# All four v tiles of group 0 in the opening of an eight-core attention kernel

## The chip, the cores and the metric

One Trainium2 chip, eight of its cores, one launch. Each core computes 8 of the 64 graphs and needs nothing from the others. The metric is the device time of one execution in microseconds, set by the slowest core; the median of several runs is given.

## The reference, cut to what matters

x has 64 graphs of 128 rows by 512, adj is a 0/1 matrix of 128 by 128 for each graph. All is float32.

```python
h = relu(layernorm(x))
edge = ln1(attn(q(h), k(h), v(h), adj.T) + h)           # layer 0
node = ln2(attn(q2(h), ek(edge), ev(edge), adj) + h)    # layer 1
out  = x + ln3(node + w2(gelu(w1(node))))               # 512 -> 2048 -> 512
```

Attention has 8 heads of 64 and a masked softmax. q, k, v, q2, ek and ev are 512 by 512 matrices with a bias.

## The kernel before

**Tiles.** The 8 graphs of a core are two groups of four (`GROUPS`, `GB`). A projection of a group is four output tiles of 128 by 512, one bank of PSUM each. A float32 product is made as three products of its high and low parts (`w_hi`, `w_lo`, `hT_hi`, `hT_lo`), so a tile has 4 quarters of the weight (k = 0 to 3) by 3 matmuls, 12 in all, and is run in two halves of 6 (`half_tile`). A v or ev tile belongs to one graph: graph m of the group stands as the stationary operand and the weight quarter moves. A q, k, q2 or ek tile belongs to one block of 128 output columns and has all four graphs as the moving operand. `half_tile` uses the two banks of `ps_tile` in turn, by the tile's number `n % 2`, and before a new tile waits for the eviction of tile n - 2. q, k, q2 and ek tiles are evicted by ScalarE, v and ev tiles by VectorE, each with its bias; both count into `s_evac[n % 2]`.

**Opening.** SyncE loads the first four graphs, then the weights in the order of `W_ORDER` (v in four quarters, the others whole) through three staging buffers; a buffer is loaded again when all low parts of its former weight are made. VectorE makes the statistics of each graph, GpSimd the factors (`norm_factors`), ScalarE the normalised relu (`relu_x`), TensorE the transposes of each graph in four pieces (`turn`, L976), ScalarE the high part of the result (`turn_hi`, L696), VectorE the low part (`turn_lo`, L832). Between, VectorE and GpSimd split the four quarters of v. TensorE starts with `WARM_UPS` = 12 identity products (L1023), waits for each graph's relu and turns it, and then runs `FIRST_TILES`: v of graph 0, four q tiles, four k tiles. ScalarE evicts them in this order and splits the weights of k after the first q tile and those of q2 after the fourth. VectorE evicts v of graph 0 once the bias has landed.

**Layer 0.** Eight units (graph b, heads of one parity). Scores of two units are made at once (L1046); then, for each unit, VectorE adds the mask, takes the peak and subtracts it (L887, L890, L892), ScalarE takes exp (L764), TensorE transposes (`pt`, L1055), ScalarE evicts (L753), TensorE multiplies by the values (`av`, L1068), VectorE divides (`norm`, L900, L906) and GpSimd adds h (`add_h`, L646). The `pt` and `av` of a unit are run behind the next unit's shift. After two units a graph's row goes through statistics (VectorE), `ln_row` (GpSimd) and `apply` (ScalarE, L772), and is turned. One list of steps, made by `attention_steps`, gives every engine its order; each engine takes from it the steps that are its own. In it the halves of the remaining projection tiles are put between the steps of TensorE: `L0_TILES` names the tiles (v of graphs 1 to 3 and the four q2 tiles), `L0_HALVES` how many halves stand in each unit, and what is left runs in the bridge to layer 1 with `BRIDGE_TILES`. In layer 0 of group 0 ScalarE and GpSimd also split the weights ek and ev (`LATE_PIECES`): the high parts (`piece_hi`) in units 0 to 3, the low parts (`piece_lo`, GpSimd, L615) in units 1 to 4, two a unit. GpSimd has there besides the mask of layer 1 (unit 2), the factors of two graphs of group 1 (units 2 and 4) and the `ln_row` steps.

**Behind it.** The bridge, layer 1, the same for group 1, and the feed-forward part, with TensorE busy in nearly all of it. The two values banks `ps_av` are first written by the identity products and then by `av` of unit 0.

Of the kernel before, what the change touches and what calls it, by code (L numbers as in the profile page):

```python
# [26 lines left out]
ACT = mybir.ActivationFunctionType  # L27
# [36 lines left out]
WARM_UPS = 12  # L64
# [4 lines left out]
L0_TILES = (("v", 1), ("q2", 0), ("v", 2), ("q2", 1), ("v", 3), ("q2", 2), ("q2", 3))  # L69
BRIDGE_TILES = (("ev", 0), ("ev", 1), ("ev", 2), ("ek", 0), ("ek", 1), ("ek", 2), ("ek", 3), ("ev", 3))  # L70
FIRST_TILES = (("v", 0),) + tuple(("q", m) for m in range(KT)) + tuple(("k", m) for m in range(KT))
TILES = ([(w, 0, m) for w, m in FIRST_TILES]
         + [(w, 0, m) for w, m in L0_TILES + BRIDGE_TILES] + [(w, 1, m) for w, m in FIRST_TILES]
         + [(w, 1, m) for w, m in L0_TILES + BRIDGE_TILES]
# [4 lines left out]
L0_HALVES = (2, 1, 2, 1, 2, 1, 2, 1)  # L79
# [6 lines left out]
def attention_steps(g):  # L86
# [38 lines left out]
    for u in range(UNITS):  # L125
# [3 lines left out]
        if u == 0:  # L129
            tiles(L0_TILES)  # L130
# [36 lines left out]
        half(L0_HALVES[v] if layer == 0 else 2 if last else L1_HALVES[v])  # L167
# [169 lines left out]
def build(nc, x, adj_by_layer, w, cols, bias_rows, n2, w1, w2, ffn_cols, ffn_rows, out):  # L337
# [10 lines left out]
    with ctx:  # L348
# [88 lines left out]
        ps_down = ps_scores + ps_av  # L437

# [244 lines left out]
        def _(act):  # L683
# [33 lines left out]
            def evac(n):  # L717
                kind, g, m = TILES[n]
                if kind in ("v", "ev"):
                    return  # L720
                act.wait_ge(s_tile, n + 1)
                if kind == "up":
                    if m == 3:
                        act.wait_ge(s_turn_lo[("n2", 0)], GB)
                    dst, bias = early_up[m], bias_up[:, m:m + 1]
                else:
                    dst = {"q": proj_q, "k": proj_k, "q2": proj_q2, "ek": proj_ek}[kind][:, m, :]
                    bias = col[:, COL[kind], m:m + 1]
                nc.scalar.activation(dst, ps_tile[n % 2][:, :], ACT.Identity, bias=bias).then_inc(s_evac[n % 2], 1)  # L729
# [14 lines left out]
            for n in range(len(FIRST_TILES)):  # L744
                evac(n)
                if n in (1, 4):
                    for k in range(KT):
                        split_hi(2 if n == 1 else 3, k)
# [61 lines left out]
        def _(dve):  # L810
# [36 lines left out]
            def evac(n):  # L847
                kind, _, b = TILES[n]
                if kind not in ("v", "ev"):
                    return  # L850
                dve.wait_ge(s_tile, n + 1)
                if (kind, b) == ("ev", 0):
                    dve.wait_ge(s_bias_ev, 16)
                dst = (val_v if kind == "v" else val_ev)[:, b, :, 0:HD]
                nc.vector.tensor_tensor(dst, ps_tile[n % 2][:, :].rearrange("p (h d) -> p h d", h=H),
                                        bias_row[kind][:, :].rearrange("p (h d) -> p h d", h=H),
                                        ALU.add).then_inc(s_evac[n % 2], 1)
# [4 lines left out]
            split_first(0)  # L862
            split_first(1)
            turn_lo("h", 0, 0)
            split_first(2)
            turn_lo("h", 0, 1)
# [3 lines left out]
            for i, k in LO_BY["dve"][KT:]:  # L870
                split_lo(i, k)
                if (i, k) == (1, 1):
                    dve.wait_ge(s_const, 32)
                    evac(TILE_NO[("v", 0, 0)])
# [97 lines left out]
        def _(pe):  # L972
# [6 lines left out]
            def half_tile(n, part):  # L979
# [3 lines left out]
                if part == 0 and n >= 2:  # L983
# [3 lines left out]
                    if before == "up" and f >= EARLY_UPS:  # L987
                        pe.wait_ge(s_gelu, f + 1)
                    else:
                        pe.wait_ge(s_evac[n % 2], n // 2)  # L990
# [20 lines left out]

            def down(f, b, start, stop):
# [8 lines left out]

            for _ in range(WARM_UPS):
                nc.tensor.matmul(ps_av[0][:, 0:P], ident[:, :], ident[:, :], start=True, stop=True)  # L1023
# [3 lines left out]
            for n in range(len(FIRST_TILES)):  # L1027
                half_tile(n, 0)
                half_tile(n, 1)
# [138 lines left out]
```

## Time and profile before

| | us |
|---|---|
| median of 3 runs | 415.55 (415.03 to 416.06) |
| the profiled execution, its own time | 414.85 |
| span of its slowest core, core 6 | 412.7 |
| spans of the eight cores | 408.7 to 412.7 |
| TensorE busy | 394.9 (96%) |
| VectorE, ScalarE, GpSimd busy | 242.8, 171.9, 124.7 |

The span goes from the first to the last instruction of a core; the time of the execution holds 2.15 us more. Engines in the rows are PE (TensorE matmul), PEld (its weight load), DVE (VectorE), ACT (ScalarE), POOL (GpSimd) and SPq (SyncE's queue). Idle time in square brackets is that of the engine just before the instruction, with what ended it. A buffer is shown by its name without number, and matmul pieces overlap in the pipeline, so the distance of two starts is what one costs.

### The profile page before, as it was taken

What the parts mean: (1) busy time and instruction counts of PE and PEld (TensorE: products, weight loads), DVE (VectorE), ACT (ScalarE), POOL (GpSimd) and SP (SyncE); (2) the same over time, 40 slices, a digit from 0 to 9 for tenths busy, and PEclk for the clock granted to TensorE, in tenths of its full rate; (3) what the DMA queues carried; (4) which work ended last, traced back from release to release, by engine and by line L of the source; (5) the groups of instructions that cost most, each with busy time, mean ns of one, the idle gap of its engine ahead of it and who ended that gap; (6) DMA issues with size and microseconds to landing.
All of it is one profiled execution on the core that took longest, in us unless ns stands there. A gap on an engine that the chain in (4) does not pass through costs nothing.

```text
span 412.7 us, 5810 instructions; the slowest of 8 cores (408.7 to 412.7 us)
## 1 busy us (share of the span) xinstructions
PE 394.9 (96%) x2104; PEld 328.8 (80%) x2104; DVE 242.8 (59%) x417; ACT 171.9 (42%) x306; POOL 124.7 (30%) x169
## 2 busy tenths in 40 slices
PE   6799997999999999999999999999999999999993
PEld 5687886888888888887888888788888888888872
DVE  4622776652546669976457875763872856512165
ACT  3543557644245556865735666522421011111110
POOL 4510496222032225221001232003950119800015
PEclk9699998999999999999999999999999999999998
DMA  7996000030002324261112423325100013000002
GB/s 198 230 258 231 2 26 29 25 103 0 0 2 65 115 78 128 78 172 60 51 51 59 128 72 78 106 73 161 68 2 0 28 51 127 2 0 0 2 0 102
DMA packets 18315, 30.54 MB, mean 74 GB/s; under 512 B 2032, under 2 KB 4080, under 8 KB 18288
## 3 DMA queue, kind: packets, MB, share of 16 engines
q1 hardware_dynamic: 18288, 30.18, 24.8%
q8 instruction: 17, 0.28, 0.3%
q14 instruction: 10, 0.08, 0.1%
HBM read 27.03 MB, written 3.15 MB: 73 GB/s over the span
## 4 chain that ended last, share of the span: by engine, by line
PE 77%; DMA 7%; DVE 5%; POOL 4%; ACT 3%; issue 2%; SPq 1%; POOLq 0%; DVEq 0%
PE bank L1007 43%; PE bank L1016 20%; PE bank L1068 5%; DMA proj_q<-in_w_q 4%; PE bank L1046 4%; PE bank L1055 3%; DMA proj_ek<-in_w_q 3%; PE bank L976 2%; DVE prob L892 1%; ACT row L772 1%; DVE peak L890 1%; DMA x_row<-in_ffn_w 1%; DVE prob L887 1%; POOL ln_row L604 1%; POOL w_ev_lo L615 1%
## 5 line engine op out<-in xcount | busy, mean ns | idle before, releaser
L646 POOL TENSOR_TENSOR row<-row,h_row 128x256 f32<-128x256 f32 x32 | 23.9, 746 | 97.5 <-DVE row L906 97.4
L799 ACT ACTIVATE proj_k<-bank,bias_up 128x512 f32<-128x512 f32 x24 | 16.5, 688 | 82.0 <-PE bank L1007 82.0
L1007 PE MATMUL bank<-hT_hi,w_q_hi 128*128 128x512 f32 x96 | 39.4, 411 | 0.0
L932 DVE CAST act_hi<-proj_k 128x512 fp32r<-128x512 f32 x24 | 16.7, 695 | 37.8 <-PE bank L1016 37.4
L1007 PE MATMUL bank<-hT_hi,w_q_lo 128*128 128x512 f32 x96 | 37.7, 392 | 0.0
L1007 PE MATMUL bank<-hT_lo,w_q_hi 128*128 128x512 f32 x96 | 37.4, 390 | 0.0
L764 ACT ACTIVATE prob<-prob 128x512 f32<-128x512 f32 x32 | 20.1, 628 | 33.4 <-DVE prob L892 33.4
L753 ACT ACTIVATE probT<-bank 128x512 f32<-128x512 f32 x32 | 19.0, 595 | 21.8 <-PE bank L1055 21.8
L887 DVE TENSOR_TENSOR prob<-bank,mask 128x512 f32<-128x512 f32 x32 | 21.9, 685 | 10.3 <-PE bank L1046 10.3
L672 POOL TENSOR_SCALAR var_out<-mv_out 128x1 f32<-128x1 f32 x8 | 5.1, 634 | 73.6 <-DVE mv_out L952 73.6
L892 DVE TENSOR_TENSOR prob<-prob,peak 128x512 f32<-128x512 f32 x32 | 23.6, 736 | 1.1
L1055 PE MATMUL bank<-ident,prob 128*128 128x128 f32 x128 | 20.2, 280 | 2.9 <-ACT prob L764 2.7
L934 DVE TENSOR_TENSOR act_lo<-proj_k,act_hi 128x512 fp32r<-128x512 f32 x24 | 22.4, 934 | 0.8
L890 DVE TENSOR_REDUCE peak<-prob 128x4 f32<-128x512 f32 x32 | 22.0, 686 | 1.1
L900 DVE RECIPROCAL recip<-bank 128x4 f32<-128x4 f32 x32 | 5.5, 173 | 27.0 <-PE bank L1068 24.2
L1007 PEld LDWEIGHTS bank<-hT_hi,w_q_lo 128*128 128x128 f32 x96 | 18.0, 188 | 4.1
L1007 PEld LDWEIGHTS bank<-hT_lo,w_q_hi 128*128 128x128 f32 x96 | 18.1, 189 | 3.2
L1007 PEld LDWEIGHTS bank<-hT_hi,w_q_hi 128*128 128x128 f32 x96 | 18.1, 188 | 3.2
L1007 PE MATMUL bank<-hT_hi,w_k_hi 128*128 128x512 f32 x48 | 19.5, 407 | 0.5 <-ACT proj_k L729 0.5
L1055 PEld LDWEIGHTS bank<-ident,prob 128*128 128x128 f32 x128 | 14.3, 144 | 5.8 <-ACT prob L764 3.7
L1007 PE MATMUL bank<-hT_hi,w_k_lo 128*128 128x512 f32 x48 | 18.8, 391 | 0.0
L1007 PE MATMUL bank<-hT_lo,w_k_hi 128*128 128x512 f32 x48 | 18.7, 390 | 0.0
(192 smaller groups left out, 1071.1 us busy)
## 6 DMA issues: line engine op xcount, KB each, us to landing
x_row<-in_ffn_w SPq DMA_DIRECT2D x32, 256.0 KB, 2.6
h_row<-in_x SPq DMA_DIRECT2D x18, 256.0 KB, 2.7
val_v<-in_x SPq DMA_DIRECT2D x8, 256.0 KB, 3.3
x_row<-in_x SPq DMA_DIRECT2D x6, 256.0 KB, 3.8
proj_q<-in_w_v SPq DMA_DIRECT2D x4, 256.0 KB, 6.4
proj_ek<-in_w_q SPq DMA_DIRECT2D x1, 1024.0 KB, 11.1
val_ev<-in_w_k SPq DMA_DIRECT2D x1, 1024.0 KB, 15.3
proj_q<-in_w_q SPq DMA_DIRECT2D x1, 1024.0 KB, 17.2
```

The source lines that it names most:

```text
L646: nc.gpsimd.tensor_tensor(dst, dst, parity_heads(h_row[b % 2][:, :], par), ALU.add).then_inc(s_add, 1)
L753: nc.scalar.activation(probT[:, :], ps_probT[:, :], ACT.Copy).then_inc(s_pt_evac, 1)
L764: nc.scalar.activation(prob[unit % 2][:, :], prob[unit % 2][:, :], ACT.Exp, scale=SCALE).then_inc(s_exp, 1)
L887: nc.vector.tensor_tensor(dst, src, mask[layer][:, v // 2, :].unsqueeze(1).broadcast_to([P, HU, P]), ALU.add).then_inc(s_masked, 1)
L890: nc.vector.tensor_reduce(peak[:, unit % 2, :], dst, AX.X, ALU.max).then_inc(s_peak, 1)
L892: nc.vector.tensor_tensor(dst, dst, peak[:, unit % 2, :].unsqueeze(2).broadcast_to([P, HU, P]), ALU.subtract).then_inc(s_shift, 1)
L932: nc.vector.tensor_copy(hi, act_f(f)).then_inc(s_act_hi, 1)
L934: nc.vector.tensor_tensor(lo, act_f(f), hi.bitcast(F32), ALU.subtract).then_inc(s_act, 1)
L1007: last = nc.tensor.matmul(ps_tile[n % 2][:, :], lhsT, rhs, start=(k == 0 and i == 0), stop=(k == KT - 1 and i == 2))
L1016: mm = nc.tensor.matmul(ps_down[b][:, :], a[:, b * P:(b + 1) * P], c[t], start=(start and i == 0), stop=(stop and i == 2))
L1055: last = nc.tensor.transpose(ps_probT[:, j * P:(j + 1) * P], prob[unit % 2][:, j * P:(j + 1) * P], ident[:, :])
L1068: last = nc.tensor.matmul(ps_av[par][:, j * HV:(j + 1) * HV], probT[:, j * P:(j + 1) * P], (val_ev if layer else val_v)[:, b, 2 * j + par, ...
```

## The change

Group 0 gets tile lists of its own. The opening has all four v tiles and then q and k (`OPEN_TILES`). The v tiles are not run one after the other but by weight quarters: `OPEN_UNITS` lists (graph, quarter) in an order that follows the arrival of graphs and quarters, and each v tile has a bank of its own, the two tile banks and the two values banks (`tile_bank`). Two of these units stand between the transposes of graph 2 and those of graph 3, the others behind. There are 14 identity products at the start instead of 12, and 4 more after the transposes of graph 0 and after those of graph 1. VectorE evicts the four v tiles in a row where it evicted one, and makes the low part of graph 1 before it splits the third quarter of v instead of after. In layer 0 of group 0 the tiles are the four of q2 alone, with 6 halves in the units instead of 12; 2 halves are left to the bridge as before. Group 1 keeps its lists.

```diff
-WARM_UPS = 12
+WARM_UPS = 14
+WARM_BETWEEN = 4
-L0_TILES = (("v", 1), ("q2", 0), ("v", 2), ("q2", 1), ("v", 3), ("q2", 2), ("q2", 3))
+L0_TILES = ((("q2", 0), ("q2", 1), ("q2", 2), ("q2", 3)),
+            (("v", 1), ("q2", 0), ("v", 2), ("q2", 1), ("v", 3), ("q2", 2), ("q2", 3)))
...
-TILES = ([(w, 0, m) for w, m in FIRST_TILES]
-         + [(w, 0, m) for w, m in L0_TILES + BRIDGE_TILES] + [(w, 1, m) for w, m in FIRST_TILES]
-         + [(w, 1, m) for w, m in L0_TILES + BRIDGE_TILES]
+OPEN_TILES = tuple(("v", b) for b in range(GB)) + FIRST_TILES[1:]
+OPEN_UNITS = ((0, 0), (0, 1), None, (1, 0), (1, 1), (0, 2), (1, 2), (2, 0), (2, 1), (2, 2), (0, 3), (1, 3), (2, 3),
+              (3, 0), (3, 1), (3, 2), (3, 3))
+TILES = ([(w, 0, m) for w, m in OPEN_TILES]
+         + [(w, 0, m) for w, m in L0_TILES[0] + BRIDGE_TILES] + [(w, 1, m) for w, m in FIRST_TILES]
+         + [(w, 1, m) for w, m in L0_TILES[1] + BRIDGE_TILES]
...
-L0_HALVES = (2, 1, 2, 1, 2, 1, 2, 1)
+L0_HALVES = ((1, 1, 1, 0, 1, 1, 0, 1), (2, 1, 2, 1, 2, 1, 2, 1))
...
+        def tile_bank(n):
+            return (ps_tile + ps_av)[n] if n < GB else ps_tile[n % 2]
...
-            for n in range(len(FIRST_TILES)):
+            for n in range(len(OPEN_TILES)):
                 evac(n)
-                if n in (1, 4):
+                if n in (GB, GB + 3):
                     for k in range(KT):
-                        split_hi(2 if n == 1 else 3, k)
+                        split_hi(2 if n == GB else 3, k)
...
             split_first(1)
-            turn_lo("h", 0, 0)
+            turn_lo("h", 0, 1)
             split_first(2)
-            turn_lo("h", 0, 1)
...
-                    evac(TILE_NO[("v", 0, 0)])
+                    for b in range(GB):
+                        evac(TILE_NO[("v", 0, b)])
...
+                    if n in (GB, GB + 1):
+                        pe.wait_ge(s_evac[n % 2], 1)
+                    elif before == "up" and f >= EARLY_UPS:
-                    if before == "up" and f >= EARLY_UPS:
...
+            def open_units(units):
+                for b, k in units:
+                    pe.wait_ge(s_turn_lo[("h", 0)], b + 1)
+                    wait_lo(pe, 0, k)
+                    for i, (a, c) in enumerate(((0, 0), (0, 1), (1, 0))):
+                        last = nc.tensor.matmul(tile_bank(b)[:, :], hT[a][:, k, b * P:(b + 1) * P], (w_hi, w_lo)[c]["v"][:, k, :],
+                                                start=(k == 0 and i == 0), stop=(k == KT - 1 and i == 2))
+                    if k == KT - 1:
+                        last.then_inc(s_tile, 1)
...
-            for _ in range(WARM_UPS):
-                nc.tensor.matmul(ps_av[0][:, 0:P], ident[:, :], ident[:, :], start=True, stop=True)
+            def warm(count):
+                for _ in range(count):
+                    nc.tensor.matmul(ps_av[0][:, 0:P], ident[:, :], ident[:, :], start=True, stop=True)
+            warm(WARM_UPS)
             for b in range(GB):
                 pe.wait_ge(s_relu, b + 1)
                 turn(("h", 0), b, (x_row if b < 2 else h_row)[b % 2])
-            for n in range(len(FIRST_TILES)):
+                if b < GB - 2:
+                    warm(WARM_BETWEEN)
+                elif b == GB - 2:
+                    open_units(OPEN_UNITS[:OPEN_UNITS.index(None)])
+            open_units(OPEN_UNITS[OPEN_UNITS.index(None) + 1:])
+            for n in range(GB, len(OPEN_TILES)):
                 half_tile(n, 0)
                 half_tile(n, 1)
```

The line `turn_lo("h", 0, 0)` stands behind `split_first(1)` in both.

## Rows read from the trace of the kernel before

**Rows 1.** The page, busy time of each engine, core 6.

```profile
PE 394.9 (96%) x2104; PEld 328.8 (80%) x2104; DVE 242.8 (59%) x417; ACT 171.9 (42%) x306; POOL 124.7 (30%) x169
```

**Rows 2.** The spans of the cores.

```profile
core 0: 410.9 us, clock 0.989
core 6: 412.7 us, clock 0.984
```

**Rows 3.** Timeline, TensorE, opening: start us, duration us, instruction, [idle before].

```profile
1.55 5.39 PE L1023 MATMUL bank<-ident 128*128 128x128 f32 x24 [1.55 <-POOL ident L590]
...
7.60 0.66 PE L976 MATMUL bank<-ident,x_row 128*128 128x128 f32 x4 [0.66 <-ACT x_row L686]
...
8.99 0.66 PE L976 MATMUL bank<-ident,x_row 128*128 128x128 f32 x4 [0.74 <-ACT x_row L686]
...
11.04 1.11 PE L976 MATMUL bank<-ident,h_row 128*128 128x128 f32 x4 [1.39 <-ACT h_row L686]
...
13.51 1.11 PE L976 MATMUL bank<-ident,h_row 128*128 128x128 f32 x4 [1.35 <-ACT h_row L686]
...
14.27 0.77 PE L1007 MATMUL bank<-w_v_hi,hT_hi 128*128 128x512 f32 x1
...
18.36 0.40 PE L1007 MATMUL bank<-hT_hi,w_q_hi 128*128 128x512 f32 x1
...
29.26 0.39 PE L1007 MATMUL bank<-hT_hi,w_k_hi 128*128 128x512 f32 x1
```

**Rows 4.** Windows of 1 us: each engine's busy time, granted clock, DMA share, GB/s.

```profile
10.00:11.00 1.00, 0.00 (x0) 0.00 (x0) 0.97 (x3) 0.83 (x2) 0.84 (x3) 0.56 0.75 127
...
16.00:17.00 1.00, 1.00 (x4) 0.71 (x4) 0.77 (x2) 1.00 (x3) 0.00 (x0) 0.52 0.71 51
17.00:18.00 1.00, 1.00 (x6) 0.82 (x5) 0.52 (x1) 0.76 (x2) 0.68 (x1) 1.00 1.22 242
...
65.00:66.00 1.00, 1.00 (x3) 0.76 (x3) 0.85 (x4) 1.00 (x2) 0.83 (x3) 0.50 0.00 0
```

**Rows 5.** Timeline, ScalarE and VectorE in the opening.

```profile
10.89 0.58 ACT L696 ACTIVATE hT_hi<-bank 128x512 fp32r<-128x512 f32 x1
...
13.36 0.58 ACT L696 ACTIVATE hT_hi<-bank 128x512 fp32r<-128x512 f32 x1
...
15.29 0.69 DVE L832 TENSOR_TENSOR hT_lo<-bank,hT_hi 128x512 fp32r<-128x512 f32 x1
...
19.07 0.69 DVE L855 TENSOR_TENSOR val_v<-bank,bias_v 128x512 f32<-128x512 f32 x1 [1.54 <-DMA bias_v<-in_n2e_v_b]
```

**Rows 6.** Timeline, TensorE at the end of the opening.

```profile
35.37 0.50 PE L1007 MATMUL bank<-hT_hi,w_k_hi 128*128 128x512 f32 x1 [0.50 <-ACT proj_k L729]
...
41.07 1.56 PE L1046 MATMUL bank<-proj_k,proj_q 64*128 64x128 f32 x16
```

**Rows 7.** Timeline, unit 0 of layer 0.

```profile
44.62 0.63 ACT L764 ACTIVATE prob<-prob 128x512 f32<-128x512 f32 x1 [2.05 <-DVE prob L892]
...
45.44 0.60 PE L1055 MATMUL bank<-ident,prob 128*128 128x128 f32 x4
...
45.85 2.53 POOL L615 TENSOR_TENSOR w_ek_lo<-proj_ek,w_ek_hi 128x512 fp32r<-128x512 f32 x2 [16.95 <-ACT w_ek_hi L715]
...
49.55 0.73 POOL L646 TENSOR_TENSOR row<-row,h_row 128x256 f32<-128x256 f32 x1 [1.18 <-DVE row L906]
```

**Rows 8.** Timeline, GpSimd's queue to the transposes of unit 4.

```profile
50.24 3.00 POOL L615 TENSOR_TENSOR w_ek_lo<-proj_ek,w_ek_hi 128x512 fp32r<-128x512 f32 x2
53.33 1.93 POOL L596 TENSOR_SCALAR mask<-mask 128x512 f32<-128x512 f32 x1
...
61.24 0.67 POOL L606 TENSOR_SCALAR ln_row<-mv_row,ln_row 128x1 f32<-128x1 f32 x1 [0.18 <-POOL ln_row L604]
...
64.03 0.66 PE L1055 MATMUL bank<-ident,prob 128*128 128x128 f32 x4 [2.09 <-ACT prob L764]
```

**Rows 9.** Timeline, exp and transposes of unit 6.

```profile
72.67 0.62 ACT L764 ACTIVATE prob<-prob 128x512 f32<-128x512 f32 x1
...
74.16 0.61 PE L1055 MATMUL bank<-ident,prob 128*128 128x128 f32 x4
```

More of the change, by code:

```diff
@@ L129, in attention_steps @@
         if u == 0:
-            tiles(L0_TILES)
+            tiles(L0_TILES[g])
         if u == LAYER_UNITS:
@@ L166, in attention_steps @@
             out.append(("ln_x", (u - 2) // 2))
-        half(L0_HALVES[v] if layer == 0 else 2 if last else L1_HALVES[v])
+        half(L0_HALVES[g][v] if layer == 0 else 2 if last else L1_HALVES[v])
         if first and layer == 0 and v < 5:
@@ L728, in evac @@
                     bias = col[:, COL[kind], m:m + 1]
-                nc.scalar.activation(dst, ps_tile[n % 2][:, :], ACT.Identity, bias=bias).then_inc(s_evac[n % 2], 1)
+                nc.scalar.activation(dst, tile_bank(n)[:, :], ACT.Identity, bias=bias).then_inc(s_evac[n % 2], 1)
             def keep():
@@ L854, in evac @@
                 dst = (val_v if kind == "v" else val_ev)[:, b, :, 0:HD]
-                nc.vector.tensor_tensor(dst, ps_tile[n % 2][:, :].rearrange("p (h d) -> p h d", h=H),
+                nc.vector.tensor_tensor(dst, tile_bank(n)[:, :].rearrange("p (h d) -> p h d", h=H),
                                         bias_row[kind][:, :].rearrange("p (h d) -> p h d", h=H),
@@ L862, in _ @@
             split_first(0)
+            turn_lo("h", 0, 0)
             split_first(1)
-            turn_lo("h", 0, 0)
+            turn_lo("h", 0, 1)
             split_first(2)
-            turn_lo("h", 0, 1)
             turn_lo("h", 0, 2)
```

## The prediction

> **What bounds the kernel now.** I read the page first. TensorE is busy for 394.9 us of a span of 412.7 us [rows 1], so what can be won is idle time of TensorE and time at the lower of its two clocks, and what can be lost is new idle time. Then the cores: the slowest has 412.7 us, core 0 for one 410.9 us [rows 2], so no single core is far from the others. Then I followed TensorE through the opening (up to the first scores at 41.07) and through layer 0 of group 0, since the change moves work from the second to the first.
>
> In the opening [rows 3] the reader sees the transposes of the four graphs (L976) stand apart, at 7.60, 8.99, 11.04 and 13.51, each behind its relu on ScalarE. The clock falls in this stretch: the granted clock is 0.56 from 10 to 11 us, 0.52 from 16 to 17 and 1.00 after it [rows 4]; that is 1.2 GHz from about 10 to 17 us and 2.4 GHz on either side. The first v tile, 12 matmuls, runs from 14.27 to 18.36, 4.09 us. From 18.36 to 29.26 the 48 matmuls of the q tiles take 10.90 us, 0.227 us each [rows 3], 2.72 us a tile, 1.36 us a half. From there TensorE has no gap but one of 0.50 us [rows 6]: the opening after 14.27 is bound by TensorE's own work.
>
> In layer 0 each pair of units has scores, then per unit DVE's shift, ScalarE's exp, four transposes (L1055), values (L1068), and halves of projection tiles as filling. The filling looks as if it set the pace, but one wait says otherwise: the transposes of unit 4 come at 64.03 after 2.09 us of idle, released by exp [rows 8]. That exp stands on ScalarE behind the apply of graph 0, which waits for GpSimd's norm factor (61.24, done 61.91). GpSimd has no room before it: from add_h of unit 0 at 49.55 [rows 7] it goes on with two low pieces (3.00 us), the mask (1.93 us), factors, add_h, two more pieces, and that factor [rows 8]. So the first five units are bound by GpSimd's queue, and TensorE's filling there is only cover.
>
> **The opening.** Removed from its gaps: nothing. Added: 36 matmuls of v1 to v3, 36 x 0.227 = 8.17 us at the higher clock, 14 instead of 12 identity products, and two lots of 4.
> - Identity products: 12 took 5.39 us [rows 3], 0.45 us each; at double the clock 0.22. Two more end at 6.94 + 0.45 to 0.90 = 7.4 to 7.8 against the first transposes at 7.60; four between take 0.9 to 1.8 us. At 0.9 they fit between transposes that stand 1.4 and 2.0 us apart. At 1.8 the later transposes slip, but ScalarE takes the banks only at 10.89 and 13.36 [rows 5], behind its relus, so at most 0.4 us reaches the fourth. I take 0, with 0.4 as the upper end.
> - Transposes of graph 2 are still released at 11.04; (0,0) and (0,1), 6 matmuls, 1.36 us, fit before graph 3 at 13.51. This is work in a gap.
> - Graph 3's transposes take 0.44 us at the higher clock, to 13.95. Then 42 matmuls: 42 x 0.227 = 9.53, to 23.48. Their inputs are there: the last low part of h is 15.29 + 0.69 [rows 5] and graph 3's units come last; swapping turn_lo of graph 1 with the third v weight costs DVE nothing, since both are needed only after 13.95.
> - q starts at 23.48 instead of 18.36. Eight tiles, 96 x 0.227 = 21.79, and 0.04 to the scores: 45.31. The stall of 0.50 and the slower restart behind it (0.37) go: ScalarE's split of q2 waited then for its weights and held the eviction of a k tile; it now starts 5 us later, with the weights landed. So the first scores move from 41.07 to 45.31: **+4.24 us**. Bounds: no lower than 4.1 (42 matmuls after 13.9 are fixed), and if the clock stays low to 17 us as before, 4 matmuls instead of about 13 are done by then and the six before graph 3 take 2.6 us: about +6.3.
> - Edits at no cost. DVE evicts four v tiles in a row after the v bias (19.07 [rows 5]); behind its wait, now up to 23.5, stand the low parts of k, needed only by the k tiles at 34.4. q0 and q1 take the two tile banks again, with the evictions of v0 and v1 due by about 21; v2 and v3 use the value banks, empty until layer 0. The low parts of k end 5 us later, and with them SP's issue of the ev weights and, queued behind it, the loads of h and x for layer 0. These have layer 0's own delay as cover, and ev pieces are split only from unit 2 on; without that cover each us would count in full.
>
> **Layer 0.** Six of twelve filling halves leave, 8.17 us, and three evictions of DVE. I walk it from the first scores (before at 41.07), in us after it.
> - Unit 0: exp ends at 4.2 (44.62 + 0.63) [rows 7]. Filling is one half, to 2.9, so TensorE now idles 1.3 us and the transposes come at 4.2 instead of 4.4. GpSimd's first two pieces start at 4.8 (45.85) and take 2.53 as before. add_h of unit 0 came at 8.48 (49.55); DVE now starts the shift of unit 1 without an eviction before it, one half less is ahead of the values, and add_h comes at 7.55. Hard bound: the pieces end at 7.35, so no more than 1.13 us can be won here. I take 0.93.
> - From there GpSimd's queue is unchanged up to the factor at 61.24, so the transposes of unit 4 come 0.93 us earlier, at 22.96 - 0.93 = 22.03, though four halves (5.45 us) before them are gone. The idle time before them grows from 2.1 to about 4.4 us, with 3 us more in the units before, the 1.3 of unit 0 among them.
> - Units 4 to 6: two more halves go. exp of unit 6 ends at 31.60 + 0.62 = 32.22 before (72.67) and the transposes that wait for it came at 33.09 (74.16) [rows 9]. Now they follow exp at once. exp itself hangs on unit 4 by DVE's shifts, GpSimd's last pieces and factors and the load of h, all shifted by 0.93: 31.3. So the transposes come at 31.35: **1.74 us** won. After them one half, values, turn, one half as before.
>
> **Sum**: +4.24 - 1.74 = +2.5 us. The rest of the program is the same, TensorE-bound, and simply starts later. The profiled execution had 414.85 us beside a span of 412.7; the median of the runs is 415.55. So 417.35 by the profile's own time and **418.0** by the median.
>
> The Trainium skill (GPSIMD Engine Reference, 1. Specifications) says that GpSimd shares SBUF interfaces with VectorE and contends with VectorE instructions that read two SBUF inputs. The trace agrees: two such pieces took 2.53 us in one place and 3.00 in another [rows 7, 8]. With fewer instructions on VectorE the queue could by that rule shorten by up to 0.5 us, and the time would be 417.5.
>
> **Rivals.**
> 1. Layer 0 absorbs all: faster. If what I call GpSimd's queue is in truth paced by TensorE, the 8.17 us that leave are won in full: 4.24 - 8.17 = -3.9, so 411.6. It is no slower than before from the point where the transposes of unit 4 come 2.5 us earlier than I have them, at 19.5 after the scores, or the later units give as much. For it: all TensorE work that leaves was on a chain at 96% busy. Against it: the 2.09 us wait that already stands there. 0.16. That the units overlap better than my walk, and half of the gap closes, gives 416: 0.10.
> 2. The opening stays at 1.2 GHz. For it: it is what rows 4 show now, and there are still gaps of about 0.6 us before graphs 2 and 3. Against it: the clock fell after gaps of 0.66, 0.74 and 1.39 us [rows 3], and identity products now stand in the last two. 417.95 + 2.1 = 420.1. 0.14.
> 3. The new gap of 1.3 us in unit 0, and those of units 2 and 3, let the clock fall while add_h still hangs on TensorE; then the 0.93 is gone and more: about 419.1. From 65 to 66 the granted clock is 0.50 [rows 4], after 2.09 us of idle, so longer idle does cost here. 0.08.
>
> My forecast has the other 0.52. The Trainium skill (TensorE: Matmul & The Clock Gate, What's actually happening) says "the default state is throttled, and activity releases the throttle"; by that rule the filled gaps keep the opening high, as in my sum, and the emptied ones of layer 0 turn it low, as in rival 3.
>
> **How the numbers follow.** The forecast's own cases run from 416.9 (bound of 1.13 in unit 0, less contention, the clock high after unit 4) to 418.9. With rivals 2 and 3 and half of rival 1 the range is 414.0 to 420.6. A measurement tells about 0.3%, 1.25 us, from no change. Faster: rival 1, 0.16. Same: the half-closed gap and the lower edge of the forecast, 0.18. Slower: 0.66.
>
> **What would show it.** Right: v matmuls end and q begins near 23.5, first scores near 45.3, with granted clock 1.00 from 10 to 17 us; no 0.50 us stall among the k tiles; transposes of unit 4 22.0 us after the first scores with an idle time of over 4 us before them, released by exp; those of unit 6 near 31.4. Wrong: unit 4 within 20 us of the scores (rival 1), a clock near 0.5 in the opening (rival 2), or add_h of unit 0 later than 8.5 after the scores (rival 3). A slower stage behind layer 0, from loads that now come late, would make the whole sum wrong.

## The result, and the profile after

The changed kernel takes 421.12 us (median of 4 runs, 419.54 to 422.54) against 415.81 of the kernel before, measured beside it: a ratio of 1.0136, 95% interval 1.011 to 1.0162. It is slower, as forecast, but by 5.3 us and not by 2.5, and it lies above the range, whose upper end was 420.6. The profiled execution took 419.54 us (before: 414.85); its slowest core has a span of 417.4 us. Three executions of 450 us and more, in which the cores of one die showed a lower clock than the others, are left out of the times below.

The page of the kernel after, busy time, and its spans (answer to rows 1 and 2):

```profile
PE 396.6 (95%) x2124; PEld 329.9 (79%) x2124; DVE 242.9 (58%) x417; ACT 172.5 (41%) x306; POOL 123.3 (30%) x169
```

```profile
core 0: 415.3 us, clock 0.993
...
core 5: 417.4 us, clock 0.989
```

TensorE is busy for 1.7 us more in a span that is 4.7 us longer: most of the loss is idle time. These are the slowest cores of the two profiled executions, core 6 before and core 5 after.

On core 5 the opening went as forecast. The timeline of TensorE on core 5, start and duration (answers to [rows 3] and [rows 6]):

```profile
9.85 0.64 PE L986 MATMUL bank<-ident,h_row 128*128 128x128 f32 x4
...
11.49 0.50 PE L1030 MATMUL bank<-w_v_hi,hT_hi 128*128 128x512 f32 x1 [0.99 <-DVE hT_lo L841]
...
13.41 0.60 PE L986 MATMUL bank<-ident,h_row 128*128 128x128 f32 x4
...
23.42 0.39 PE L1019 MATMUL bank<-hT_hi,w_q_hi 128*128 128x512 f32 x1
...
45.27 1.56 PE L1077 MATMUL bank<-proj_k,proj_q 64*128 64x128 f32 x16
```

The first two v units stand before the transposes of graph 3, the first of them after a wait of 0.99 us for the low part of graph 0; q begins at 23.42 (forecast 23.48), the scores at 45.27 (forecast 45.31), and no k tile waits. The clock, by windows (answer to [rows 4]; the third number from the right is the granted clock):

```profile
10.00:11.00 1.00, 0.49 (x5) 0.25 (x3) 0.97 (x3) 0.27 (x1) 0.92 (x2) 1.00 1.07 324
...
16.00:17.00 1.00, 1.00 (x6) 0.84 (x5) 0.91 (x2) 1.00 (x3) 0.00 (x0) 1.00 1.05 289
...
65.00:70.00 5.00, 2.81 (x9) 2.43 (x10) 2.21 (x7) 3.91 (x6) 4.66 (x8) 0.66 0.02 7
...
75.00:80.00 5.00, 4.18 (x19) 3.45 (x19) 4.39 (x10) 3.68 (x6) 0.94 (x2) 0.68 0.21 52
```

From 10 to 17 us it is 1.00, that is 2.4 GHz, on all eight cores. In layer 0 of group 0 it now falls to 1.2 GHz twice on core 5, for a part of the stretch from 65 to 70 us and again from 75 to 80. The timeline of that layer, core 5 (answer to [rows 7 to 9]): the transposes of units 0, 4, 6 and 7, the add_h of unit 0 and the GpSimd work ahead of unit 4.

```profile
49.50 0.66 PE L1086 MATMUL bank<-ident,prob 128*128 128x128 f32 x4 [1.08 <-ACT prob L773]
...
50.05 2.97 POOL L624 TENSOR_TENSOR w_ek_lo<-proj_ek,w_ek_hi 128x512 fp32r<-128x512 f32 x2 [24.17 <-ACT w_ek_hi L724]
...
53.13 0.73 POOL L655 TENSOR_TENSOR row<-row,h_row 128x256 f32<-128x256 f32 x1
...
53.83 2.98 POOL L624 TENSOR_TENSOR w_ek_lo<-proj_ek,w_ek_hi 128x512 fp32r<-128x512 f32 x2
...
64.80 0.27 POOL L615 TENSOR_SCALAR ln_row<-mv_row,ln_row 128x1 f32<-128x1 f32 x1 [0.18 <-POOL ln_row L613]
...
67.19 1.12 PE L1086 MATMUL bank<-ident,prob 128*128 128x128 f32 x4 [4.16 <-ACT prob L773]
...
76.21 0.66 PE L1086 MATMUL bank<-ident,prob 128*128 128x128 f32 x4 [0.82 <-ACT prob L773]
...
82.35 0.60 PE L1086 MATMUL bank<-ident,prob 128*128 128x128 f32 x4
```

The new waits are these: 1.08 us in unit 0, 4.16 us instead of 2.09 before unit 4, 0.82 us before unit 6. After the scores the transposes of unit 4 come at 21.92 us and those of unit 6 at 30.94 (forecast 22.03 and 31.35). Then 6.14 us pass to those of unit 7, where 4.51 passed before: that is the second low clock.

Where the 5.25 us of the mean span went, by the same events on all eight cores of the two profiled executions:

| us, mean of 8 cores | before | after | |
|---|---|---|---|
| first scores | 40.08 | 45.12 | +5.04 |
| from there to the transposes of unit 4 | 22.97 | 21.93 | -1.04 |
| to those of unit 6 | 9.23 | 9.28 | +0.05 |
| to those of unit 7 | 4.51 | 5.34 | +0.83 |
| to the end of the span | 334.05 | 334.42 | +0.37 |
| span | 410.84 | 416.09 | +5.25 |

The opening pays 5 us. Layer 0, from which 8.2 us of TensorE work was taken, gives back 0.16.

### The profile page after: what moved, and what is told of

It is laid out like the page before. It is cut to its first block, busy times and chain, and to the rows that moved or that the text cites. A ratio compares the mean times of both kernels' runs of the same rounds, so it can differ in the third digit from the quotient of the medians.

```text
span 417.4 us, 5862 instructions; the slowest of 8 cores (415.0 to 417.4 us)
## 1 busy us (share of the span) xinstructions
PE 396.6 (95%) x2124; PEld 329.9 (79%) x2124; DVE 242.9 (58%) x417; ACT 172.5 (41%) x306; POOL 123.3 (30%) x169
## 4 chain that ended last, share of the span: by engine, by line
PE 82%; DVE 6%; POOL 4%; ACT 3%; DMA 3%; issue 2%; SPq 0%; POOLq 0%; DVEq 0%
PE bank L1019 46%; PE bank L1039 20%; PE bank L1099 5%; PE bank L1077 3%; PE bank L1086 3%; PE bank L1030 3%; PE bank L986 2%; DMA h_row<-in_x 2%; DMA x_row<-in_ffn_w 1%; ACT row L781 1%; ACT prob L773 1%; DVE peak L900 1%; DVE prob L902 1%; DVE prob L897 1%; POOL ln_row L613 1%
## 5 line engine op out<-in xcount | busy, mean ns | idle before, releaser
L1019 PE MATMUL bank<-hT_hi,w_q_hi 128*128 128x512 f32 x96 | 40.4, 421 | 0.0
L1019 PE MATMUL bank<-hT_lo,w_q_hi 128*128 128x512 f32 x96 | 38.3, 398 | 0.0
L944 DVE TENSOR_TENSOR act_lo<-proj_k,act_hi 128x512 fp32r<-128x512 f32 x24 | 22.4, 935 | 0.8
L1099 PEld LDWEIGHTS bank<-val_v,probT 128*128 128x128 f32 x128 | 17.3, 198 | 3.3 <-ACT probT L762 2.0
```

The costliest lines, as they stand in the source:

```text
L944: nc.vector.tensor_tensor(lo, act_f(f), hi.bitcast(F32), ALU.subtract).then_inc(s_act, 1)
L1019: last = nc.tensor.matmul(ps_tile[n % 2][:, :], lhsT, rhs, start=(k == 0 and i == 0), stop=(k == KT - 1 and i == 2))
L1099: last = nc.tensor.matmul(ps_av[par][:, j * HV:(j + 1) * HV], probT[:, j * P:(j + 1) * P], (val_ev if layer else val_v)[:, b, 2 * j + par, ...
```

## The experiments

Each time is a median, each ratio is to the kernel before in the same session. "Unit n" stands for the transposes of unit n, in us after the first scores, as read from the timelines of the cores.

### Only the identity products

```diff
-WARM_UPS = 12
+WARM_UPS = 14
...
                 turn(("h", 0), b, (x_row if b < 2 else h_row)[b % 2])
+                if b < GB - 2:
+                    warm(4)
```

> The kernel before with only the identity products of the change: 14 at the start, 4 after the transposes of graphs 0 and 1. What of the opening is the clock alone. My theory: the granted clock stays at 1.00 from 10 to 17 us and the v tile takes 2.7 instead of 4.1 us, but the q tiles then wait for the low parts of their own weights, which GpSimd ends at 19.9 us, so the first scores come only 0.5 to 1 us earlier, and the time is 414.8 to 415.3 (ratio 0.998 to 0.9995). Rival: all of the 1.4 us comes through, 414.2 (0.997). Rival: the products delay the transposes and it is slower, above 1.000.

415.18 us, ratio 1.0012 (0.9991 to 1.0033): no difference that can be measured; of the 0.5 to 1 us of my theory nothing is to be seen. The mean of the first scores over the cores is 40.27 us against 40.08 in the profile of before. The clock stays at 2.4 GHz from 10 to 17 us on five of the eight cores, where it stayed up on none before, so the products mostly do what they are for. Core 4 shows where a part of the time goes (the timeline of TensorE, then of GpSimd):

```profile
16.31 0.39 PE L1008 MATMUL bank<-hT_hi,w_q_hi 128*128 128x512 f32 x1
...
19.07 0.50 PE L1008 MATMUL bank<-hT_hi,w_q_hi 128*128 128x512 f32 x1 [0.27 <-POOL w_q_lo L616]
```

```profile
16.42 2.59 POOL L616 TENSOR_TENSOR w_q_lo<-proj_ek,w_q_hi 128x512 fp32r<-128x512 f32 x2 [3.20 <-ACT w_q_hi L716]
```

The q tile starts at 16.31 and is held for the low parts of its weights, which GpSimd ends at 19.0; the four q tiles take 11.74 us instead of 10.90. Core 4 still keeps the rest and has the earliest first scores of its execution, 39.02. On six of the other seven cores TensorE waits for the low parts of h, v or q, up to 1.46 us. So on the mean a faster v tile alone is worth nothing: there is room for work ahead of the q weights, and e7 below tests whether a second v tile fits into it.

### Layer 0 without the work, and without the opening's price

```diff
-OPEN_UNITS = ((0, 0), (0, 1), None, (1, 0), ..., (3, 3))
+OPEN_UNITS = ((0, 0), (0, 1), None, (0, 2), (0, 3), (1, 3), (2, 3), (3, 3))
...
-                    for i, (a, c) in enumerate(((0, 0), (0, 1), (1, 0))):
+                    for i, (a, c) in enumerate(((0, 0), (0, 1), (1, 0))[:1 if b else 3]):
...
```

> The changed kernel without the work of three v tiles: of v1, v2 and v3 one matmul each is made in the opening instead of 12, so 33 matmuls (7.5 us of TensorE) are left out altogether, and the values of three graphs are wrong. This measures what layer 0 of group 0 gives back by itself when six halves leave it. My theory: the transposes of unit 4 come 21.9 us after the first scores as in the changed kernel and those of unit 7 36 to 37 us after, against 36.7 before, so nearly nothing comes back; with first scores at about 40 us the time is 414.5 to 416.5 (ratio to before 0.997 to 1.002). Rival, that TensorE's work is what counts: 7.5 us less than the changed kernel minus what it lost, so about 408 to 410 (0.985).

415.76 us, ratio 1.0021 (0.999 to 1.0052). TensorE does 7.5 us less than in the changed kernel, layer 0 has six halves less than before, and nothing is won against the kernel before. The opening isn't quite without its price: the q tiles wait for the eviction of a v tile, and the first scores come at 40.69 us on the mean, 0.6 later. Unit 7 comes 36.74 us after them on the mean, against 36.72 before: taking the six halves out of layer 0 gave nothing back. On core 1, TensorE:

```profile
39.80 1.56 PE L1076 MATMUL bank<-proj_k,proj_q 64*128 64x128 f32 x16
...
61.74 1.12 PE L1085 MATMUL bank<-ident,prob 128*128 128x128 f32 x4 [4.19 <-ACT prob L772]
...
77.13 0.60 PE L1085 MATMUL bank<-ident,prob 128*128 128x128 f32 x4
```

Scores at 39.80, unit 4 at 21.94 with a wait of 4.19 us, unit 7 at 37.33 (before: 36.0 on four cores where the clock stayed up, 37.6 on three where it fell behind unit 4). The rival that TensorE's work sets the time (408 to 410) is out.

### GpSimd's queue shortened, in both kernels

The same edit was made in the changed kernel (e3) and in the kernel before (e4), where 7 and 8 stand for 10 and 11:

```diff
             make_mask(0)
+            make_mask(1)
+            for k in range(KT):
+                split_lo(4, k)
...
-        if u == 2 or (first and u == LAYER_UNITS + 2):
+        if (u == 2 and not first) or (first and u == LAYER_UNITS + 2):
...
-        if first and layer == 0 and 1 <= v <= 4:
-            out.extend([("piece_lo", 2 * v - 2), ("piece_lo", 2 * v - 1)])
+        if first and layer == 0 and 1 <= v <= 2:
+            out.extend([("piece_lo", 2 * v + 2), ("piece_lo", 2 * v + 3)])
...
+                if n in (10, 11):
+                    for k in ((0, 1) if n == 10 else (2, 3)):
+                        split_hi(4, k)
```

The ev high pieces stand in units 0 and 1 instead of 2 and 3.

> The changed kernel with GpSimd's queue in layer 0 shortened: the mask of layer 1 and the four low pieces of ek are made in the opening, where GpSimd stands idle, and the ek high pieces there too. 7 us leave GpSimd's queue ahead of unit 4. My theory that this queue and the low clock behind its wait ate the gain: the wait before unit 4's transposes falls from 4.2 us to under 1, unit 7's transposes come 30 to 33 us after the first scores instead of 36.6, the cores differ less, and the time is 415 to 417 (0.998 to 1.003 of before). Rival, that the softmax chain itself holds the units once the filling is gone: 36 us as now, time 420 to 421.

> The kernel before with the same relief of GpSimd's queue. My theory: the wait of 2.1 us before unit 4's transposes and the low clock behind it go, so 2 to 4 us, 411.5 to 413.5 (0.990 to 0.995). Rival, softmax chain: nothing, 415.5.

In the kernel before: 411.95 us, ratio 0.9939 (0.992 to 0.9958). Unit 4 comes at 21.35 without a wait, unit 7 at 34.35; the clock in the layer is 0.99 or 1.00 everywhere. In the kernel before, too, the queue and the low clock behind its wait had a price, 2.5 us together. This falls in the range that I expected.

In the changed kernel: 418.99 us, ratio 1.011 (1.0058 to 1.0162), not the 415 to 417 that I expected, although the wait before unit 4 fell to 0.9 us as forecast. The cores show why. The spans of cores 3 and 5, and TensorE on core 3:

```profile
core 3: 410.4 us, clock 0.997
core 5: 419.6 us, clock 0.981
```

```profile
44.47 1.56 PE L1083 MATMUL bank<-proj_k,proj_q 64*128 64x128 f32 x16
...
49.64 0.66 PE L1092 MATMUL bank<-ident,prob 128*128 128x128 f32 x4 [2.02 <-ACT prob L779]
...
64.11 0.66 PE L1092 MATMUL bank<-ident,prob 128*128 128x128 f32 x4 [0.91 <-ACT prob L779]
...
71.82 0.66 PE L1092 MATMUL bank<-ident,prob 128*128 128x128 f32 x4 [0.82 <-ACT prob L779]
...
76.38 0.60 PE L1092 MATMUL bank<-ident,prob 128*128 128x128 f32 x4
```

Where the clock stayed up, as here, unit 7 comes at 31.91, 4.6 us better. On the other seven it fell behind the waits of 0.69 and 0.82 us around unit 6, on five of them behind the 2.02 us as well, and their unit 7 came at 33.5 to 36.3. The other half of what this execution lost, the slowest of the four, is in the opening. On core 5 the first scores come at 49.26, since TensorE waits for the low part of graph 0 ahead of the first v unit:

```profile
13.63 0.50 PE L1036 MATMUL bank<-w_v_hi,hT_hi 128*128 128x512 f32 x1 [2.88 <-DVE hT_lo L847]
```

Of the 9.2 us between the two spans, 4.8 are there before the first scores (49.26 against 44.47) and 4.4 come up to unit 7 (36.29 against 31.91). Three of the eight cores have first scores at 46.6 or later, which the products of the opening, present here, did not prevent.

The 2.02 us is my own edit's. It makes the exp of unit 0 0.95 us late, and ScalarE waits for VectorE there. The timelines of VectorE and GpSimd on core 3:

```profile
47.28 1.64 DVE L908 TENSOR_TENSOR prob<-prob,peak 128x512 f32<-128x512 f32 x1
```

```profile
45.86 2.52 POOL L624 TENSOR_TENSOR w_ek_lo<-proj_ek,w_ek_hi 128x512 fp32r<-128x512 f32 x2 [0.19 <-ACT w_ek_hi L727]
```

VectorE's subtraction for unit 0 takes 1.64 us beside GpSimd's two ek pieces; in the changed kernel, where no piece stands beside it, it takes 0.69, and the difference is the 0.95. The versions below avoid most of it.

### The clock in layer 0

```diff
-                    pe.wait_ge(s_exp, unit + 1)
                     wait(pe, s_pt_evac, unit)
+                    for _ in range({0: 4, 4: 16, 6: 3}.get(unit, 0)):
+                        nc.tensor.matmul(ps_probT[:, 0:P], ident[:, :], ident[:, :], start=True, stop=True)
+                    pe.wait_ge(s_exp, unit + 1)
```

> The changed kernel with identity products put in front of the transposes of units 0 (4 products), 4 (16) and 6 (3) of group 0's layer 0, where TensorE only waits; nothing else. They show what the low clock costs there. Theory that the waits turn the clock low twice, behind unit 4 and behind unit 6: granted clock 1.00 in 40 to 90 us on every core, unit 7's transposes 34.9 to 35.5 us after the first scores on all cores instead of 35.8 to 37.2, so 1.3 us less on the mean and 2 us less on the slowest core, 417.5 to 419. Rival that the clock is only a side effect and the chain of the other engines sets all times: no change, 420 to 421.

419.16 us, ratio 1.0124 (1.0089 to 1.016). Core 5, TensorE, and two windows with the granted clock:

```profile
61.97 3.79 PE L1085 MATMUL bank<-ident 128*128 128x128 f32 x32
...
66.33 0.66 PE L1088 MATMUL bank<-ident,prob 128*128 128x128 f32 x4 [0.57 <-ACT prob L773]
...
79.16 0.60 PE L1088 MATMUL bank<-ident,prob 128*128 128x128 f32 x4
```

```profile
65.00:70.00 5.00, 4.43 (x35) 3.82 (x35) 2.46 (x6) 3.15 (x6) 4.09 (x6) 1.00 0.01 3
75.00:80.00 5.00, 5.00 (x33) 4.39 (x32) 3.54 (x8) 3.93 (x9) 2.09 (x5) 1.00 0.17 52
```

Six of eight cores keep 2.4 GHz through the layer, and on these unit 4 is where it was (21.95) and unit 7 comes at 34.77, against a mean of 36.55 in the changed kernel. So 1.8 us of what layer 0 failed to give back was the clock. The ratio by itself doesn't show it, as its interval overlaps that of the changed kernel (1.011 to 1.0162). The mean of all core spans does: it is 415.2 us over all runs against 416.6, while that of the kernel before was 410.8 in its profile and 411.0 to 411.2 in the later sessions. The slowest core still lies 2.2 us above this mean, as in the changed kernel (2.4): keeping the clock up in layer 0 did not bring the cores closer together. What is left between units 0 and 4 is the queue, which is the same with and without products.

### The relief with the opening's products, and one v tile moved

In the kernel before (e6) and in a version with v0 and v1 in the opening (e7), two of the ek high pieces stand behind h_again of unit 0, so that the exp of unit 0 is late by only 0.3 us:

```diff
         if v % 2 == 0:
             out.append(("h_again", run, v // 2))
+        if first and u == 0:
+            out.extend([("piece_hi", 2), ("piece_hi", 3)])
```

Both have the identity products of the opening. The version with v0 and v1 differs from the changed kernel further in (the indices that follow from `OPEN_V` are left out):

```diff
-OPEN_TILES = tuple(("v", b) for b in range(GB)) + FIRST_TILES[1:]
+OPEN_V = 2
+OPEN_TILES = tuple(("v", b) for b in range(OPEN_V)) + FIRST_TILES[1:]
+OPEN_UNITS = ((0, 0), (0, 1), None, (1, 0), (1, 1), (0, 2), (1, 2), (0, 3), (1, 3))
...
-L0_TILES = ((("q2", 0), ("q2", 1), ("q2", 2), ("q2", 3)),
+L0_TILES = ((("v", 2), ("q2", 0), ("v", 3), ("q2", 1), ("q2", 2), ("q2", 3)),
...
-L0_HALVES = ((1, 1, 1, 0, 1, 1, 0, 1), (2, 1, 2, 1, 2, 1, 2, 1))
+L0_HALVES = ((2, 1, 1, 1, 2, 1, 1, 1), (2, 1, 2, 1, 2, 1, 2, 1))
...
+            return ps_av[n] if n < OPEN_V else ps_tile[n % 2]
...
```

> The kernel before, with the relief of GpSimd's queue (mask of layer 1 and the ek pieces in the opening; two of the ek high pieces now behind h_again of unit 0, so that the exp of unit 0 isn't late by 0.85 us) and the identity products of the opening. My theory: unit 0's transposes at 4.4 us after the scores instead of 5.2, unit 7's at 33.6, and the time 410.5 to 411.8 (0.991 to 0.9935 of before). Rival: the opening's variation from the arrival of the weights hides it, 412.

> As the run before it, but with v0 and v1 made in the opening by weight quarters, each in a values bank, and layer 0 with v2, v3 and q2 in halves (2, 1, 1, 1, 2, 1, 1, 1). My theory: one v tile is what the opening takes for nothing, since with v0 alone the q tiles wait for the low parts of their weights until 19.9 us; so the first scores stay at about 40 us, not later, and unit 7's transposes come 2 us earlier than in the run before, 31.6 us after the scores; 408.8 to 410.5 (0.987 to 0.991). Rival: each v tile costs its 2.7 us in the opening, then the first scores come at 42.5 us and the time is 411.5.

> The changed kernel with the relief in the same form and identity products in front of the transposes of units 0 (4), 4 (4) and 6 (3): all four v tiles in the opening, with GpSimd's queue and the clock both out of the way. What is left is the softmax chain of the other engines. Theory: first scores at 45.2 us, unit 7's transposes 31 us after them on all cores; 412 to 414 (0.994 to 0.999), still behind the kernel before with the relief, since the opening pays 5 us and the chain gives back no more than 2.5. Rival that the relief makes the whole change pay: 410 or less.

> A quarter-size version of the change, with GpSimd's queue as it was: v0 and v1 in the opening by weight quarters, in the values banks, v2 and v3 left in layer 0, halves (2, 1, 1, 1, 2, 1, 1, 1), and the identity products. My theory: the first scores stay at 40 us (one v tile is free in the opening) and the transposes of unit 4 at 23 us after them, with an idle time of about 3.5 us, since GpSimd's queue holds them; so no gain from the two halves ahead of unit 4, at most 0.5 us behind it, and the time is 414 to 415.5 (0.999 to 1.0025). Rival, that moving less is simply better and the relief not needed: 412.5 or less (0.995).

| | time | ratio, interval | first scores, mean | unit 4 | unit 7 |
|---|---|---|---|---|---|
| e6, before + relief and products | 411.85 | 0.9936, 0.9916 to 0.9955 | 39.92 | 21.13 | 34.14 |
| e7, v1 moved + relief | 410.77 | 0.991, 0.9895 to 0.9924 | 40.05 | 20.25 | 32.80 |
| e8, all v moved + relief | 416.38 | 1.0043, 1.0015 to 1.0071 | 45.32 | 19.1 to 20.4 | 31.4 to 32.6 |
| e9, v1 moved, no relief | 414.55 | 1.0016, 0.9992 to 1.0041 | 40.35 | 22.4 to 22.95 | 35.8 to 38.0 |

e6 and e7 are at or just over the slow edge of what I expected; e7 beats both kernels. The intervals of e6 and e7 overlap, but the mean of all core spans is 408.2 to 409.0 us in the four executions of e6 and 407.0 to 407.5 in those of e7. Two readings of e7, on cores 4 and 1:

```profile
17.18 0.39 PE L1027 MATMUL bank<-hT_hi,w_q_hi 128*128 128x512 f32 x1
...
39.03 1.56 PE L1085 MATMUL bank<-proj_k,proj_q 64*128 64x128 f32 x16
```

```profile
42.34 1.56 PE L1085 MATMUL bank<-proj_k,proj_q 64*128 64x128 f32 x16
...
62.58 0.61 PE L1094 MATMUL bank<-ident,prob 128*128 128x128 f32 x4
...
75.13 0.60 PE L1094 MATMUL bank<-ident,prob 128*128 128x128 f32 x4
```

One v tile more in the opening leaves the first scores where they were (40.05 against 40.08): it fits into the room that e1 pointed to. It shortens layer 0 by 1.3 us, not by the 2 I expected, once the queue is out of the way. Without the relief (e9) it gives nothing, since the units ahead of unit 4 end at the queue's time and the clock falls on seven of the eight cores in that layer. The relief pays by itself (e4, e6), the moved tile only behind it. With all four v tiles moved (e8), queue and clock both looked after, unit 7 comes only 1.4 us earlier than in e7 on six of the eight cores, and the opening takes about 5 us for it. The rival that the relief would make the whole change pay is out.

e8 came out 2.4 us over the upper end of what I expected, and one core of its profiled execution shows a part of it. The spans of three cores, and TensorE on core 2:

```profile
core 2: 417.4 us, clock 0.983
core 3: 411.4 us, clock 0.990
core 4: 409.9 us, clock 0.996
```

```profile
14.40 0.80 PE L1038 MATMUL bank<-w_v_hi,hT_hi 128*128 128x512 f32 x1 [3.81 <-DVE hT_lo L849]
...
17.36 1.05 PE L994 MATMUL bank<-ident,h_row 128*128 128x128 f32 x4
```

Most cores end near 411 us, one, whose inputs landed late (the v quarters took 10.3 us to land, against 6.2 on core 4 of the same execution), at 417.4. Its first scores come at 50.72. The first v unit waits 3.81 us for the low part of graph 0. It stands ahead of the transposes of graph 3, which come at 17.36, against 12.35 to 12.97 on the other cores; from there to the q tiles it takes 11.5 us instead of 10.0, with the clock low for a part, and the q and k tiles have no idle time that could take any of it up.

In the profiled executions of e3, e5 and e8 every core with first scores after 46 us has this wait, of 1.21 to 3.81 us, and the latest first scores are at 49.26, 47.92 and 50.72. In the kernels with one or two v tiles in the opening the latest were at 40.68 to 43.87. The slowest core shows the same over all runs: it lies 2.2 to 3.4 us above the mean of the cores in the five kernels with four v tiles in the opening, and 1.0 to 1.9 in those with one or two (e2, which has the order but makes only a part of the tiles: 2.1). A version with four v tiles and none of them ahead of graph 3's transposes wasn't run, so how much of this the order causes is open.

### The changed kernel without the identity products

```diff
-WARM_UPS = 14
-WARM_BETWEEN = 4
+WARM_UPS = 12
+WARM_BETWEEN = 0
```

> The changed kernel without the added identity products: 12 at the start, none between the transposes. Theory that they keep the clock up in the opening: granted clock near 0.5 to 0.8 from 10 to 17 us as before, first scores 1 to 2 us later (46 to 47 us), time 422 to 423. Rival: the two v quarters before graph 3's transposes keep the clock up by themselves: 421, as the changed kernel.

421.37 us, ratio 1.0158 (1.0129 to 1.0186), an interval that overlaps that of the changed kernel. From 10 to 17 us two cores had the clock up all the time and their first scores at 44.8 and 44.9; six had it low for a part (0.60 to 0.79), and on four of these the first scores came at 46.5 to 49.2. Core 4, 10 to 17 us:

```profile
10.00:17.00 7.00, 6.98 (x23) 5.40 (x24) 6.35 (x12) 3.79 (x8) 2.44 (x3) 0.60 0.96 320
```

On core 4 TensorE is busy for 6.98 of these 7 us, so the low clock alone is to blame there: first scores at 46.54, about 1.7 us late. On the three cores that are later than 46.6 TensorE also stands idle for 1.5 to 2.6 of the 7 us, for inputs, and how much of their delay the products would have saved isn't shown; cores as late are found in e3 and e8, which have the products. So neither theory holds whole: the v units alone don't keep the clock up, and the median of the time doesn't show it.

## Why the prediction was right or wrong

**Right: the direction, and what holds unit 4.** On the slowest core q starts at 23.42 and the first scores move from 41.07 to 45.27, +4.20 us (term: +4.24). GpSimd's queue holds unit 4: 21.92 us after the scores (22.03), with a wait of 4.16 us (about 4.4). e2 and e4 show both halves of the argument by themselves. Behind graph 3's transposes no wait came for bias, k splits or loads. Rival 1, that layer 0 absorbs all, and rival 2, the low clock in the opening, did not come. Rival 3 had the right kind of cause, a low clock behind a new wait, at the wrong place: its sign, an add_h of unit 0 later than 8.5 us, did not come (7.86).

**Partly luck: the time of unit 4.** add_h of unit 0 came at 7.86 and not at 7.55, since GpSimd's first two pieces took 2.97 us. The miss was made up in the last step of the norm factor, which took 0.27 us instead of 0.67; nothing in the forecast said so.

**Wrong: the term for layer 0, -1.74 us.** It was read at unit 6 and carried to the end of the layer with "one half, values, turn, one half as before". On the slowest core it was even better than that up to unit 6, 33.09 to 30.94, -2.15 (on the mean of the cores -0.99). But the changed kernel has a wait of 0.7 us before the values of unit 5 and of 0.82 us before the transposes of unit 6, and behind them the clock fell again on four of eight cores, the slowest among them: 6.14 us instead of 4.51 to unit 7. On the slowest core the layer gave 37.60 - 37.08 = 0.52 us, on the mean 0.16. e5 measured the cause: with products in the waits unit 7 comes at 34.77. The forecast gave a low clock a price only where add_h would feel it, and gave the step from unit 6 to unit 7 none.

**Wrong: a sum over one core.** All terms were taken from core 6, the slowest of the profiled execution of before. Two spans, 412.7 and 410.9, were read as "no single core is far from the others", but the eight lie between 408.7 and 412.7. Core 6 had the latest first scores (41.07; mean 40.08), the latest transposes of graph 3 (13.51; mean 12.55) and one of the three low stretches behind unit 4. On the mean of the cores the opening costs 5.04 us and not 4.20. The two v units ahead of graph 3 were "work in a gap" on core 6; on the mean they and their wait put graph 3's transposes off from 12.55 to 13.24, by 0.7 us. And the stalls among the q and k tiles that went were worth 0.6 us on the mean, against 0.86 on core 6.

**Left out: the spread of the cores.** The time is that of the slowest of eight. Over all runs the slowest span of the kernel before is 1.6 us above the mean (25 runs), that of the changed kernel 2.4 us (419.0 against 416.6, 4 runs). The profiled execution of the changed kernel is the fastest of its four and has an even opening, first scores at 44.85 to 45.32; the median, 421.12, lies 1.58 us above it, where the forecast added the 0.70 us by which the median of before lay above its profile. The low stretches of layer 0 don't explain the wider spread, since it stays where the clock is kept up (2.2 us in e5, 2.9 in e8); the late first scores of e3, e5 and e8 fit it. The three slower executions of the changed kernel have no trace, so their cause isn't shown.

**Behind unit 7.** That the rest "simply starts later" missed 1.02 us on the slowest core: 335.05 us against 334.03 (on the mean 0.37 more). Most of it is one wait that core 6 of the kernel before doesn't have:

```profile
246.40 0.65 PE L1086 MATMUL bank<-ident,prob 128*128 128x128 f32 x4 [0.82 <-ACT prob L773]
```

The exp stands on ScalarE behind pieces of the feed-forward weights, for whose loads ScalarE had waited 2.19 and 0.52 us. The same wait is found on core 0 of e1, which has the v tiles where they were, so it isn't the change's alone; the cores of e7 differ by up to 1.2 us in this part.

Together, on the slowest core of the profiled executions: 2.5 forecast, 1.2 missing in layer 0, 1.0 behind it, which gives the 4.7 us of the spans; and 0.9 us more by the median's distance from the profile.

**Contention and clock.** GpSimd's first two pieces took 2.97 us instead of 2.53, since the shift of unit 1 now runs beside them, and the shift's subtraction (VectorE, core 5) was longer too:

```profile
50.13 1.75 DVE L902 TENSOR_TENSOR prob<-prob,peak 128x512 f32<-128x512 f32 x1
```

The forecast had let the queue shorten by up to 0.5 us by way of fewer instructions on VectorE. That GpSimd contends with VectorE instructions that have two SBUF inputs, as the Trainium skill has it (GPSIMD Engine Reference, 1. Specifications), agrees with the 2.97 and 1.75 us; the use that the forecast made of it did not come true.

With products in the waits the granted clock stayed at 1.00 on six cores (e5), without them it fell behind units 4 and 6. This agrees with the Trainium skill's "the default state is throttled, and activity releases the throttle" (TensorE: Matmul & The Clock Gate, What's actually happening).

## What to carry to other kernels

In this kernel the filling that stood in front of another engine's queue cost nothing, so taking it away gained nothing; before moving work out of a stage, find the wait that ends last there and see whether it is released by something that the move doesn't shorten. TensorE's idle time can have a second price behind it, the low clock, so sum the new waits of a stage in front of each stretch of dense work, not only at the one wait that is longest. Where a launch ends with the slowest of several cores, make the sum on the mean of the cores and add the spread, instead of following the one core that was slowest in one profile. "Work in a gap" is so only if the gap and the work's inputs are there on every core.

## What the runs showed of the hardware

Waits of 0.7 and 0.82 us with 1.1 us of work between them were followed by a fall of TensorE's clock to 1.2 GHz on four of eight cores running the same program, and not on the other four; before, a single wait of 2.1 us did so on three of eight, and in e1 the same wait on none. GpSimd's subtraction of two pieces took 2.53 us where VectorE's subtraction overlapped the last 0.7 us of it, and 2.97 us where it overlapped all of VectorE's; VectorE's own took 1.24 and 1.75 us there, and 0.69 with no piece beside it. Inputs land at different times on the cores of one launch: the v quarters took 6.2 us on one core of e8 and 10.3 on another.
